# A three-layer field-crossing tower on one core: transposes, stores and rotated loads issued elsewhere, low passes held back by one item, one split item made whole

## What was changed

- `MID` goes from `T0T0T00` to `TTT0000`: layer 0's four items stand as one block behind the three of layer 2.
- The item kinds: GpSimd has eight items in a chunk instead of nine; the ninth becomes `WHOLE` (six instead of five). VectorE keeps six.
- TensorE no longer runs a split item's two low matmuls right behind its four high ones, but behind the next item's high (or whole) matmuls; at the end of a layer they are not held. The rounded parts get seven buffers instead of six, and VectorE makes its low parts five items later instead of four.
- ScalarE's places move: the second layer's directly summed half (`relu2`) from the sixth item of the last stretch to the second, the first layer's from the first to the sixth, `maps1` from the sixth to the fifth. TensorE's transposes stand at item 14 instead of 17, the stack copy at 19 instead of 22.
- The stores of the stack are issued from ScalarE's queue right behind the stack copy, the rotated loads from there at item 23, instead of from SyncE behind the chunk's replicated loads.
- The index array is loaded in four quarters, each with its own semaphore and each a step or more ahead of its gathers, instead of whole once per block. GpSimd's lane sums stand at its seventh item instead of its ninth.

```diff
-HIS = 6
+HIS = 7
...
-TRANSPOSE_PLACE = 17
-STACK_PLACE = 22
-DIRECT1_PLACE = 0
-RELU2_PLACE = 5
-MAPS1_PLACE = 5
+TRANSPOSE_PLACE = 14
+STACK_PLACE = 19
+ROT_PLACE = 23
+DIRECT1_PLACE = 5
+RELU2_PLACE = 1
+MAPS1_PLACE = 4
...
-SUM_PLACE = 8
-EARLY = 21
-LAG = 4
+SUM_PLACE = 6
+QUARTERS = [range(F * i // 4, F * (i + 1) // 4) for i in range(4)]
+LAG = 5
...
-KINDS1 = [V, G, WHOLE, G, V, G, WHOLE, G, V, WHOLE]
-KINDS2 = [V, G, WHOLE, G, V, WHOLE, G, G, V, G]
-MID = "T0T0T00"
+KINDS1 = [G, V, WHOLE, G, V, G, WHOLE, WHOLE, V, WHOLE]
+KINDS2 = [V, G, WHOLE, V, G, WHOLE, G, G, V, G]
+MID = "TTT0000"
...
             def step(t, q):
                 c = Q * t + q
-                replicate(c + 1, (q + 1) % 2, items_of(c + 1) is not LAST_ITEMS)
...
+                replicate(c + 1, (q + 1) % 2)
...
             with sp.Fori(0, BT - 2) as t:
-                load_ids(t + 2)
-                for q in range(2, Q):
-                    step(t, q)
+                step(t, 2)
+                load_ids(t + 2, 3)
+                step(t, 3)
+                load_ids(t + 3, 0)
                 step(t + 1, 0)
+                load_ids(t + 3, 1)
                 spill(t)
                 step(t + 1, 1)
+                load_ids(t + 3, 2)
...
                     if k == place(items, STACK_PLACE) and ahead:
                         stack_copy(c + 2)
+                        store_rows(act, c + 2, q % 2)
+                    if k == place(items, ROT_PLACE) and ahead:
+                        rotations(act, c + 2, q % 2)
...
+            def low_passes(c, q, k, done):
+
+                layer, j, _ = items_of(c)[k]
+                z, row = (ps_z0, ps_z1, ps_z2)[layer], split_row(layer, j)
+                lo_slot = split_slot(q, c, k, LOS)
+                wait_lo(pe, c, k)
+                for i in range(2):
+                    last = nc.tensor.matmul(z[:, :], w_hi[:, row, i, :], lo[:, lo_slot, i, :],
+                                            start=False, stop=j == I1 - 1 and i == 1)
+                last.then_inc(s_used, done)
...
-                for k in range(len(items)):
+                held = None
+                for k, (layer, j, kind) in enumerate(items):
                     if k == place(items, TRANSPOSE_PLACE) and ahead:
                         if q == Q - 2:
                             pe.wait_ge(s_spread, ROT * (t + 2))
                         transposes(c + 2, (q + 2) % Q, upto(c, at(c, 0, I0 - 1)))
-                    contract(c, q, k)
+                    ends = j == (I0 if layer == 0 else I1) - 1 or k == len(items) - 1
+                    if held is not None and ends and kind == WHOLE:
+                        low_passes(c, q, held, 1)
+                        held = None
+                    contract(c, q, k, held is None)
+                    if held is not None:
+                        low_passes(c, q, held, 1 if kind != WHOLE else 2)
+                        held = None
+                    if kind != WHOLE:
+                        held = k
+                        if ends:
+                            low_passes(c, q, k, 1)
+                            held = None
```

More of the change, by code:

```diff
@@ L233, in dlrm_tower @@
         ps_h1 = (ps_v[:, 0, :], ps_v[:, 1, :], maps1[:, :], maps2[:, :])
-        s_ids = sem("s_ids")
+        s_ids = [sem(f"s_ids{i}") for i in range(4)]
         s_cin_w = sem("s_cin_w")
@@ L244, in dlrm_tower @@
         s_rep = [sem(f"s_rep{j}") for j in range(I1)]
-        s_gather = sem("s_gather")
+        s_gather = [sem(f"s_gather{i}") for i in range(4)]
         s_w0 = sem("s_w0")
@@ L320, in make_lo, with store_rows, rotations @@
                ALU.subtract).then_inc(done, 1)
+        def store_rows(eng, n, parity):
+            eng.wait_ge(s_stack, n + 1)
+            eng.nop(nofuse=True)
+            if not isinstance(n, int) or n > 1:
+                eng.wait_ge(s_prod, upto(n - 2, I1 - 1))
+                eng.nop(nofuse=True)
+            for at_row, rows in ((0, F), (F, ROWS - F)):
+                eng.dma_start(x0rows[parity, at_row:at_row + rows, :], x0stack[0:rows, :]).then_inc(s_store, 16)
+        def rotations(eng, n, parity):
+            eng.wait_ge(s_store, 32 * (n + 1))
+            eng.nop(nofuse=True)
+            if not isinstance(n, int) or n > 0:
+                c = n - 2
+                eng.wait_ge(s_prod, upto(c, at(c, 0, I0 - 1)))
+                eng.nop(nofuse=True)
+            start = isinstance(n, int) and n == 0
+            groups = ((0, 2, s_rot_start), (2, T0 - 2, s_rot)) if start else ((0, T0, s_rot),)
+            for first, tiles, landed in groups:
+                for i in range(ROT):
+                    rows = x0rows[parity, T0 * i + first:T0 * i + first + 1, :]
+                    rows = bass.AP(rows.tensor, rows.offset, [[CHUNK, F], [1, tiles * CHUNK]])
+                    eng.dma_start(x0rot[F * i:F * (i + 1), first:first + tiles, :].rearrange("p a n -> p (a n)"),
+                                  rows).then_inc(landed, 16)
@@ L322, in _ @@
         @block.sync
         def _(sp):
[L325 to L352, removed]
@@ L354, in replicate @@
-            def replicate(n, parity, then=False):
+            def replicate(n, parity):
                 c = n - 1
@@ L366, in replicate @@
                                      rows).then_inc(s_rep[j], 16)
-                if then:
-                    store_rows(n + 1, 1 - parity)
-                    rotations(n + 1, 1 - parity)
             def spill(t):
@@ L375, in spill, with load_ids @@
                 sp.dma_start(logits[:, :, bass.ds(P * t, P)], logit[:, :, :]).then_inc(s_spill, 16)
[L377 to L381, removed]
+            def load_ids(t, i):
+                first, fields = QUARTERS[i][0], len(QUARTERS[i])
+                if not isinstance(t, int) or t > 0:
+                    sp.wait_ge(s_gather[i], 16 * fields * t)
+                    sp.nop(nofuse=True)
+                sp.dma_start(ids_sb[:, first:first + fields],
+                             ids[bass.ds(t, 1), :, first:first + fields].rearrange("o p f -> (o p) f")) \
+                    .then_inc(s_ids[i], 16)
             def step(t, q):
                 c = Q * t + q
-                replicate(c + 1, (q + 1) % 2, items_of(c + 1) is not LAST_ITEMS)
-            sp.dma_start(ids_sb[:, :], ids[0]).then_inc(s_ids, 16)
+                replicate(c + 1, (q + 1) % 2)
+            for i in range(4):
+                load_ids(0, i)
             for dst, src in ((stage, w_split.rearrange("p (k g) m -> p k g m", g=2)),
@@ L394, in _ @@
                 sp.dma_start(dst, src).then_inc(s_mlp_c, 16)
-            load_ids(1)
+            for i in range(4):
+                load_ids(1, i)
             sp.wait_ge(s_wlo, 1)
-            store_rows(0, 0)
-            rotations(0, 0)
-            replicate(0, 0, then=True)
+            store_rows(sp, 0, 0)
+            rotations(sp, 0, 0)
+            replicate(0, 0)
+            store_rows(sp, 1, 1)
+            rotations(sp, 1, 1)
             step(0, 0)
+            load_ids(2, 0)
+            load_ids(2, 1)
             step(0, 1)
+            load_ids(2, 2)
             with sp.Fori(0, BT - 2) as t:
-                load_ids(t + 2)
-                for q in range(2, Q):
-                    step(t, q)
+                step(t, 2)
+                load_ids(t + 2, 3)
+                step(t, 3)
+                load_ids(t + 3, 0)
                 step(t + 1, 0)
+                load_ids(t + 3, 1)
                 spill(t)
                 step(t + 1, 1)
+                load_ids(t + 3, 2)
             for q in range(2, Q):
@@ L431, in _, with gather @@
         def _(pool):
-            def gather(t, fields):
+            def gather(i, fields):
                 for f in fields:
@@ L436, in gather @@
                         emb[:, f, :], None, tables[f][:, :],
-                        bass.IndirectOffsetOnAxis(ap=ids_sb[:, f:f + 1], axis=0)).then_inc(s_gather, 16)
+                        bass.IndirectOffsetOnAxis(ap=ids_sb[:, f:f + 1], axis=0)).then_inc(s_gather[i], 16)
             def lane_sums(t, q):
@@ L468, in lane_sums, with step @@
                                        lanesum[:, :, 0:P], lanesum[:, :, P:half], ALU.add).then_inc(s_add, 1)
-            def step(t, q, tile=None, fields=()):
+            def step(t, q, tile=None, i=None):
                 c = Q * t + q
@@ L476, in step @@
                 start, summed = GATHER_PLACE if q == 2 else 0, SUM_PLACE
-                fields = list(fields)
+                fields = list(QUARTERS[i]) if tile is not None else []
                 for n, k in enumerate(mine):
@@ L480, in step @@
                         lane_sums(*((t, q - 1) if q else (t - 1, Q - 1)))
-                    if n == start and fields and not (isinstance(c, int) and c < 2):
-                        pool.wait_ge(s_ids, 16 * (tile + 1))
+                    if n == start and fields:
+                        pool.wait_ge(s_ids[i], 16 * (tile + 1))
```

(44 more changed lines are left out.)

## The program it belongs to

```python
for idx, (W, b) in enumerate(params):
    z = jnp.einsum('bhd,bkd,hks->bsd', x0, xk, W) + b[None, :, None]
    z = jax.nn.relu(z)
    if idx != n_layers - 1:
        half = z.shape[1] // 2
        xk = z[:, :half, :]
        direct.append(z[:, half:, :])
    else:
        direct.append(z)
logit = jnp.sum(jnp.concatenate(direct, axis=1), axis=-1)
...
h = jnp.concatenate([z, dense_ctx], axis=1)
h = jnp.maximum(h @ W_top1 + b_top1, 0.0)
h = jnp.maximum(h @ W_top2 + b_top2, 0.0)
y = h @ W_top3
```

## Baseline

| | |
|---|---|
| time, median of 3 | 2962.42 us (2961.41 to 2965.9) |
| the profiled execution's own time | 2964.76 us |
| its span | 2962.2 us |
| TensorE (PE) busy | 2531.0 us, 85% |
| VectorE (DVE) busy | 2206.9 us, 75% |
| GpSimd (POOL) busy | 2130.5 us, 72% |
| ScalarE (ACT) busy | 1409.0 us, 48% |
| queue 1, all loads and stores but the gathers: share of the 16 DMA engines | 68.7% |
| matmuls of a split item, mean of one | 505 and 406 ns on the high part, 418 ns on the low part |
| matmul instructions of a whole item, mean of one | 610 ns |
| GpSimd's `lo`, 9 in a chunk | 2388 ns each |
| GpSimd's gathers | 961 ns each, 624 in all |

### Its profile

How to read it: one execution, slowest core, us unless ns; L and a number is a source line. 1 busy time by engine, 2 the same in 40 slices (tenths; PEclk the granted TensorE clock), 3 DMA queues, 4 the chain that set the end, 5 groups by cost and what they waited for, 6 DMA issues and landing times.

```text
span 2962.2 us, 34907 instructions
## 1 busy us (share of the span) xinstructions
PE 2531.0 (85%) x8424; PEld 1613.5 (54%) x8424; DVE 2206.9 (75%) x1943; ACT 1409.0 (48%) x1571; POOL 2130.5 (72%) x1332
## 2 busy tenths in 40 slices
PE   0788889888988988898898989889888888889989
PEld 0445555555555555565555555555555555556655
DVE  0677878787777787778787777878778787888772
ACT  1344544544444454544455454445445445554544
POOL 6667777776867867787786778777677877765650
PEclk9889999999999999999999999999999999999999
DMA  3867777776776877777777777777778777777740
GB/s 78 180 153 166 181 157 160 169 168 150 171 159 151 175 163 159 170 163 171 154 174 160 158 173 163 168 153 175 153 163 182 161 157 166 167 166 167 178 107 0
DMA packets 146688, 466.00 MB, mean 157 GB/s; under 512 B 37576, under 2 KB 52040, under 8 KB 138957
## 3 DMA queue, kind: packets, MB, share of 16 engines
q1 hardware_dynamic: 126622, 459.94, 68.7%
q0 software_dynamic: 19968, 5.15, 1.8%
HBM read 455.11 MB, written 9.84 MB: 157 GB/s over the span
## 4 chain that ended last, share of the span: by engine, by line
DMA 42%; DVE 18%; issue 14%; SPq 10%; PE 7%; POOL 2%; DVEq 1%; ACT 1%; POOLq 0%; ACTq 0%
DMA x0rot<-x0rows 18%; DMA x0rows<-x0stack 18%; DVE prod L563 7%; SPq L365 7%; DVE lo L318 6%; DMA ids_sb<-ids 5%; DVE ps_v L563 3%; DVE prod L543 2%; PE ps_z L762 2%; POOL lo L318 2%; SPq L351 1%; PE ps_z L787 1%; PE ps_z L791 1%; SPq L334 1%; DVEq L289 0%
## 5 line engine op out<-in xcount | busy, mean ns | idle before, releaser
L318 POOL TENSOR_TENSOR lo<-prod,hi 128x1024 fp32r<-128x1024 f32 x576 | 1374.0, 2388 | 598.8 <-ACT hi L662 367.9
L787 PE MATMUL ps_z<-hi,w_lo 128*128 128x512 f32 x1920 | 969.4, 505 | 138.6 <-ACT direct L655 135.2
L563 DVE TENSOR_TENSOR prod<-x0rep,maps 128x1024 f32<-128x1024 f32 x896 | 1049.0, 1214 | 36.2 <-DMA x0rep<-x0rows 31.9
L762 PE MATMUL ps_z<-prod,w_sb 128*128 128x512 f32 (+1 forms) x2176 | 1053.0, 610 | 14.3 <-DVE prod L543 14.3
L791 PE MATMUL ps_z<-lo,w_hi 128*128 128x512 f32 x1920 | 645.2, 418 | 215.1 <-POOL lo L318 121.0
L662 ACT ACTIVATE hi<-ps_v 128x1024 fp32r<-128x1024 f32 x384 | 393.7, 1025 | 870.9 <-DVE ps_v L563 850.7
L787 PE MATMUL ps_z<-hi,w_hi 128*128 128x512 f32 x1920 | 779.8, 406 | 0.0
L662 ACT ACTIVATE hi<-prod 128x1024 fp32r<-128x1024 f32 x576 | 606.3, 1057 | 314.7 <-DVE prod L563 305.0
L435 POOL DMA_INDIRECT emb<-tbl,ids_sb x624 | 599.5, 961 | 143.7 <-issue 108.4
L762 PEld LDWEIGHTS ps_z<-prod,w_sb 128*128 128x128 f32 (+1 forms) x2176 | 427.2, 196 | 357.7 <-issue 300.4
L543 DVE TENSOR_TENSOR prod<-ps_x,x0rot 117x1024 f32<-117x1024 f32 (+1 forms) x256 | 277.4, 1085 | 410.4 <-DMA x0rot<-x0rows 409.0
(11 more groups left out here) (54 smaller groups left out, 381.5 us busy)
## 6 DMA issues: line engine op xcount, KB each, us to landing
x0rep<-x0rows SPq DMA_DIRECT2D x1280, 256.0 KB, 7.0
x0rot<-x0rows SPq DMA_DIRECT2D x189, 546.0 KB
emb<-tbl,ids_sb POOLq DMA_INDIRECT x624
x0rows<-x0stack SPq DMA_DIRECT2D x64, 78.0 KB
x0rows<-x0stack SPq DMA_DIRECT2D x64, 42.0 KB
x0rep<-w_split SPq DMA_DIRECT2D x1, 1920.0 KB, 8.1
logits<-logit SPq DMA_DIRECT2D x15, 128.0 KB, 11.9
x0rep<-logits SPq DMA_DIRECT2D x1, 1920.0 KB, 7.7
```

The source lines that it names most:

```text
L318: op(lo[:, split_slot(q, c, k, LOS), :, :], product_of(q, c, k), hi[:, split_slot(q, c, k, HIS), :, :].bitcast(F32), ALU.subtract).then_in ...
L563: nc.vector.tensor_tensor(out, pair(parity, j), twice(maps), ALU.mult) \
L762: last = nc.tensor.matmul(z[:, :], w[0:rows, tile, :], x[0:rows, i, :], start=first and i == 0, stop=final and i == len(tiles) - 1)
L787: nc.tensor.matmul(z[:, :], w[:, row, i, :], hi[:, hi_slot, i, :], start=j == 0 and i == 0 and w is w_lo, stop=False)
```

## On the chip

The kernel now needs 4.2% more time.

The changed kernel took 3087.84 us, median of 4 runs (3079.09 to 3090.45), against 2961.91 us of the kernel before (median of 4 as well): a ratio of 1.0418, 95% interval 1.0395 to 1.0442. The forecast was faster. That is 126 us more in all, or 2.0 us for each of the 64 chunks.

The account below looks back on a forecast made before the run. The prediction took the round trip from stack store to rotated loads, not an engine, as the bound. It took 3.7 us off each of 64 chunks: 2962 - 237 = 2725 us, 8 in 10 between 2630 and 2845 us.

Parts of the forecast that it names:

- What bounds the kernel is a round trip: Each chunk: stack stored, rotated loads issued, VectorE gets them after idling; no engine bounds; wait 89.9 us in 17 chunks.
- The change opens that loop: Stack copied three items earlier, store not queued behind replicated loads, layer 0 later: trip gets about 18 items of 24, not 13.
- 3.7 us: Gain taken per chunk, against 4.0 us if only TensorE's waits went; over 64 chunks 237 us.
- general floor near 38 us: VectorE and GpSimd busy some 33 us of each chunk, DMA engines over 30, so new waits appear near 38 us.
- The forecast's way to a slower kernel: ScalarE, issuing rotated loads, waits for the store, holding back rounded parts and TensorE; 1 us a chunk lost; slower: 0.06.

## Afterwards

### Why the prediction was wrong

**The main cause.** The kernel became slower because the three rotated loads of a chunk (546 KB each), which had stood behind the twenty replicated loads in one queue, were now issued from ScalarE's queue while the last replicated pairs were still waiting, and so delayed the last of them. VectorE needs that pair, pair 6, at item 6 of the chunk and waited 9.2 us for it in the chunk shown; and the next chunk's loads must wait for VectorE in turn, pairs 7 to 9 for items 10 to 12 and pairs 0 to 6 for items 17 to 23. With the rotated loads alone put back behind the replicated ones, and all else of the change kept, the kernel took 2606.64 us: 481 us less than the changed kernel's 3087.84 us and 12.0% less than the kernel before (interval 11.8 to 12.1%).

**"What bounds the kernel is a round trip": borne out as far as the rows go.** The forecast held that the trip from stack copy through store to rotated loads, and no engine, set the length of a chunk. The kernel before waited for it once per chunk (89.9 us in 17 chunks), and its two DMA legs are 36% of the chain of work that ended last:

```profile
DMA x0rot<-x0rows 18%; DMA x0rows<-x0stack 18%; DVE prod L563 7%; SPq L365 7%; DVE lo L318 6%; DMA ids_sb<-ids 5%; DVE ps_v L563 3%; DVE prod L543 2%; PE ps_z L762 2%; POOL lo L318 2%; SPq L351 1%; PE ps_z L787 1%; PE ps_z L791 1%; SPq L334 1%; DVEq L289 0%
```

After the change VectorE's wait for `x0rot` isn't in the stretch at all. The means of a chunk, from the first to the last group of rotated loads between 1000 and 1740 us, are 43.5 us before (16 intervals in 696 us), 45.7 us after (15 in 685 us), and 38.1 us with the loads put behind (19 in 723 us).

**"The change opens that loop", so the chunk falls by 3.7 us to near 38 us: the step that failed.** It looked at how many items of time the rotated loads would have, and not at whose place in the line they would take. The kernel had a second loop, through the replicated loads: first load, pair 6, items 6 to 10, next first load. In the changed kernel it measures 37.8 + 7.1 = 44.9 us, with the rotated loads behind pair 6 28.8 + 7.1 = 35.9 us. In both, 9.8 us of the first leg is VectorE's way to item 17, which must end before pair 0 is loaded; the rest, from pair 0 issued to pair 6 landed, is 28.0 us against 19.0 us. The difference of 9.0 us is close to the rotated loads' own time on the DMA engines. ScalarE's queue, q10, has 17.4% of the span, over 62 chunks 0.174 x 3087.1 / 62 = 8.7 us; the stores are 0.5 us of it, by the 1.2% that q10 has with the rotated loads gone from it (0.012 x 2609.6 / 62), which leaves 8.2 us. The prediction did say that the rotated loads now share the engines with the replicated ones, but it gave this no price of its own and let it stand as a part of a general floor near 38 us.

That number came out for another kernel: the change without the early rotated loads runs at 38.1 us a chunk. In part this is luck. The floor was reasoned from VectorE, GpSimd and DMA, while the busiest engine of that kernel is TensorE, 94% of the span against VectorE's 85%; and the 3.7 us were taken off one chunk of 42.35 us, where the mean was 43.5 us. The gain of that kernel is 5.5 us for each of 64 chunks.

**The forecast's way to a slower kernel (near 3025 us, with a chance of 0.06 for slower): right in direction, wrong in mechanism.** It had ScalarE held up by its wait for the store. With ScalarE doing exactly the same waits and issues, but only a seventh of the bytes in each rotated load (the other rows left out), the kernel took 2541.00 us; and with ScalarE issuing none of the loads, but SyncE issuing them ahead of the last pair, it took 3140.61 us, slower than the change itself. The bytes ahead of the pair count, not who issues them, nor in which queue. The Trainium skill's page "DMA: Bandwidth & Descriptors", section "Issuing engines are not separate DMA queues", says that DMAs of several issuers run on the same 16 DMA engines and interleave; these runs agree.

**The held low passes.** TensorE's wait for VectorE's low part, 103.0 us from 1000 to 1740 us, suggested them as the culprit. With low passes back in their old place the kernel took 3075.95 us and waited 103.7 us; with the passes held and the rotated loads put behind, it waited 1.9 us. The row names the engine that released TensorE last, not the start of the chain; VectorE makes the low part of item 4 only behind item 7, and stood still before item 6. What holding them is worth once the loads are in order wasn't tried.

**What stays open.** How the gain of 355 us, which the kernel with the rotated loads put back has over the kernel before, divides among the removed wait for the round trip, the earlier `relu2`, the earlier indices and GpSimd's lighter list was not separated. Nor was it tried to order the replicated loads differently, or to give pair 0 a second buffer so that it need not wait for item 17; either would act on the same loop.

### What to carry to other kernels

When a transfer is moved to another queue to start it earlier, ask what it now stands ahead of: on shared DMA engines, which were 84% busy here while the late pair was awaited, it can delay a transfer still queued by about its own length (9.0 us here, for some 8.2 us of loads), and the delay that matters is that of the transfer needed next. Then look for the loop that this transfer is part of, and for every buffer that gates it: here DMA and VectorE took turns for part of each chunk, and a wait of some 9 us a chunk cost 7.5 us of it (481 us over 64 chunks) although the mean DMA share from 1000 to 1740 us was only 71%. A low mean share of a resource doesn't say that it is off the path; look at its share within the wait.

### What the runs showed of the hardware

- Two queues or one made little difference here. With the rotated loads in ScalarE's queue, beside the last pairs, the wait for pair 6 was 9.21 us in the chunk shown; with them in SyncE's queue ahead of pair 6 it was 11.00 us, 1.3 us a chunk of SyncE's wait for the store among what came before it.
- The stall also cost granted clock. TensorE idled 5.43 us before 1078.31, and from 1079 to 1082 the clock was 0.50, which is 1.2 GHz; four matmul instructions of a whole item took 3.62 us there against 1.88 us at 1061.36, at full clock:

```profile
1061.36 1.88 PE L779 MATMUL ps_z<-prod,w_sb 128*128 128x512 f32 x4
...
1078.31 1.22 PE L791 MATMUL ps_z<-lo,w_hi 128*128 128x512 f32 x2 [5.43 <-DVE lo L319]
1079.33 3.62 PE L779 MATMUL ps_z<-prod,w_sb 128*128 128x512 f32 x4
```

Over the whole execution the granted clock was 0.917 after the change, 0.956 before it and 0.99 with the rotated loads put behind. This loss doesn't lengthen the loop of DMA and VectorE, so it isn't added to it: from pair 6 landed to the next first load VectorE took 7.08 us in the changed kernel, while TensorE's clock was low, and 7.08 us with the loads put behind.
